# The soft-MoE dispatch stage with its combine-weight transposes moved between the logits products of two batches later

## The chip, the cores and the metric

The kernel runs on one core of a Trainium2 chip. The metric is device time in microseconds (us) of that core for one execution. A core has five engines that run side by side, each with its own instruction queue: TensorE (PE; its weight loads are listed apart as PEld), VectorE (DVE), ScalarE (ACT), GpSimd (POOL) and SyncE (SP, which issues DMAs here). They meet only at semaphores: an instruction waits until a counter has reached a value, and everything behind it in the same queue waits too. TensorE writes its results into PSUM, eight banks of 128 partitions by 512 float32 numbers; DVE and ACT read them there. TensorE's clock is granted at one of two levels, 1.2 or 2.4 GHz; the profile shows the grant as a share, 0.50 or 1.00, or a mean between them over a stretch.

## What is computed

The program is a two-layer model on 16 batches of 153 tokens (25 image patches and 128 text tokens) of width 192. The change lies in one stage of layer 0, the first half of a soft mixture of experts:

```python
logits = jnp.einsum('bld,des->bles', xn, phin)                           # 153 tokens x 32 experts x 32 slots
d_w = jax.nn.softmax(logits, axis=-1)                                    # over the 32 slots of an expert
c_w = jax.nn.softmax(logits.reshape(b, l, E * S), axis=-1)               # over all 1024 slots
slots = jnp.einsum('bld,bles->besd', xn, d_w)                            # used by the experts, the next stage
...
return jnp.einsum('bkd,blk->bld', eo, c_w)                               # two stages later
```

The stage makes `slots`, which stays in SBUF, and `c_w` transposed (slots on partitions, tokens along the row), which goes to memory for the last line.

## The kernel before

The stage is the function `dispatch`. It runs through the 16 batches one after the other, `turn(b, u, k)` being batch b with buffer u = b mod 2. Turn 0 stands by itself, then a loop of seven pairs, then turn 15 and a rest. What each engine does for a batch:

- **TensorE, logits** (line 830): 24 products of 512 columns, 96 rows deep, in rounded float32 with the remainder carried apart, into PSUM banks 0 to 3. Six products add up into each bank.
- **DVE** (720 to 745): maximum over the slots, subtraction into `e`, remainder of the next batch's tokens (`rest`, 711), sums, reciprocals, and the dispatch weights `dw`, which release `dw_ready`.
- **ACT**: rounding of the next batch's tokens (771), the exponential of `e` in place (777), copies of results out of PSUM.
- **POOL** (759): scales `e` in place to the combine weights, after `dw_ready`.
- **TensorE, slots** (843): eight products in float32, each seen in the trace as two weight loads and two products, into banks 4 to 7. ACT copies them out in two steps, `copy_slots(b, 0)` from banks 4 and 5 and `copy_slots(b, 1)` from banks 6 and 7 (lines 785 and 786).
- **TensorE, transposes** (854): the 128 x 1024 combine weights of each of two token tiles are turned in eight blocks of 128 slots, 16 transposes (128 and 25 columns in turn) into banks 4 to 6. ACT copies these to `cwT` (793, three copies) and SP sends `cwT` to memory (675).

TensorE's order inside turn b is logits(b), slots(b-1), transposes(b-1): it computes the logits of a batch while DVE, ACT and POOL still work on the weights of the batch before. Banks 4 to 7 are used by slots and by transposes in turn, so that transposes(b-1) wait for `slots_out` (banks 4 and 5 free; from the seventh block on also bank 6), and slots(b) wait for `cwT_out`, the last of the three copies of transposes(b-1). DVE may overwrite `e` of buffer u only when the transposes of two batches back have read it (`cwT_ps`). The order in each queue is as written out in the functions; nothing is planned by costs. `cwT` has one buffer: `copy_cwT(b)` waits until `store(b-1)` has landed (`cwT_stored`).

Below, one "turn" is the time from the start of one batch's logits to the start of the next one's.

Of the kernel before, what the change touches and what calls it, by code (L numbers as in the profile page):

```python
# [13 lines left out]
B = 16  # L14
# [4 lines left out]
N = NPATCH + NTXT  # L19
# [6 lines left out]
NG = SLOTS // 128  # L26
# [6 lines left out]
TILE_AT = (NPATCH, 0)  # L33
TILE_ROWS = (NTXT, NPATCH)
# [577 lines left out]
def dispatch(nc, t, psum, slotsT):  # L612
# [8 lines left out]
    with ExitStack() as ctx:  # L621
# [3 lines left out]
        ident = sb("ident", [128, 128])  # L625
# [7 lines left out]
        e = sb("e", [128, 2, 2, SLOTS])  # L633
# [18 lines left out]
        def run(eng, turn):  # L652

            turn(0, 0, 0)
            with eng.Fori(0, B // 2 - 1) as pair:
                turn(pair * 2 + 1, 1, pair)
                turn(pair * 2 + 2, 0, pair + 1)
            turn(B - 1, 1, B // 2 - 1)

        @block.sync  # L660
        def _(sp):
            sp.dma_start(ident[:, :], t["ident"]).then_inc(s["consts_in"], 16)
            sp.dma_start(phin[:, :, :], t["ffn_phi"].rearrange("(c p) e s -> p c (e s)", p=DC)).then_inc(s["consts_in"], 16)
            sp.dma_start(scale[:, :], row_bc(t["ffn_scale"], DC)).then_inc(s["consts_in"], 16)

            def load(b, u):
                sp.dma_start(xn[:, u, 0, :], t["xn_dram"][b, NPATCH:N, :]).then_inc(s_in[u], 16)
                sp.dma_start(xn[0:NPATCH, u, 1, :], t["xn_dram"][b, 0:NPATCH, :]).then_inc(s_in[u], 16)

            def load_turned(b, u):  # L670
                sp.dma_start(xnT[:, u, :, :], t["xnT_dram"][b, :, :, :].rearrange("c p n -> p c n")).then_inc(t_in[u], 16)

            def store(b):
                sp.wait_ge(s["cwT_out"], 3 * b + 3)
                sp.dma_start(t["cwT_dram"][b, :, :, :].rearrange("g p n -> p g n"), cwT[:, :, :]).then_inc(s["cwT_stored"], 16)

            for u in range(2):
                load_turned(u, u)
                load(u, u)
            with sp.Fori(0, B // 2 - 1) as pair:  # L680
                for u in range(2):
                    b = pair * 2 + u
                    sp.wait_ge(s["xn_lo"], b + 1)
                    load_turned(b + 2, u)
                    sp.wait_ge(s["slots_ps"], 2 * b + 2)
                    load(b + 2, u)
                    store(b)
            store(B - 2)
            store(B - 1)
            sp.wait_ge(s["cwT_stored"], 16 * B)  # L690
# [73 lines left out]
        def _(act):  # L764
# [30 lines left out]

            def turn(b, u, k):
                following = not isinstance(b, int) or b
                if not (isinstance(b, int) and b == B - 1):
                    round_off(b + 1, 1 - u, k + u)
                if following:  # L800
                    copy_slots(b - 1, 0)
                softmax(b, u)
                if following:
                    copy_slots(b - 1, 1)
                    copy_cwT(b - 1)
            run(act, turn)
            for c in range(2):
                copy_slots(B - 1, c)
            copy_cwT(B - 1)
# [2 lines left out]
        def _(pe):  # L812
# [6 lines left out]
            mm.then_inc(s["norm_ps"], 1)  # L819
            pe.wait_ge(s["phin_ready"], 1)  # L820

            def logits(b, u, k):
                pe.wait_ge(s["xn_lo"], b + 1)
                pe.wait_ge(s["shifted"], b)
                for tile in range(2):
                    at = TILE_AT[tile]
                    for k in range(2):
                        parts = [(c, xp, fp) for xp, fp in ((0, 1), (1, 0), (0, 0)) for c in range(2)]
                        for n, (c, xp, fp) in enumerate(parts):
                            mm = nc.tensor.matmul(psum[:, 2 * tile + k, :], xnTs[:, xp, c, at:at + 128],  # L830
                                                  phins[:, fp, c, k * HALF:k * HALF + HALF], start=(n == 0), stop=(n == len(parts) - 1))
                mm.then_inc(s["logits"], 1)

            def slots(b, u, k):
# [4 lines left out]
                for c in range(2):  # L839
# [4 lines left out]
                                                  dw[0:rows, u, tile, k * HALF:k * HALF + HALF],  # L844
                                                  start=(tile == 0), stop=(tile == 1))
                    mm.then_inc(s["slots_ps"], 1)
                pe.wait_ge(s["cw_ready"], 2 * b + 2)
                pe.wait_ge(s["slots_out"], 2 * b + 1)
                for g in range(NG):
                    if g == 6:  # L850
                        pe.wait_ge(s["slots_out"], 2 * b + 2)
                    for tile in range(2):
                        rows, at = TILE_ROWS[tile], (g % 3) * N + TILE_AT[tile]
                        mm = nc.tensor.transpose(psum[:, 4 + g // 3, at:at + rows],
                                                 e[0:rows, u, tile, 128 * g:128 * g + 128], ident[0:rows, 0:rows])
                mm.then_inc(s["cwT_ps"], 1)

            def turn(b, u, k):
                logits(b, u, k)
                if not isinstance(b, int) or b:  # L860
                    slots(b - 1, 1 - u, k if u else k - 1)
            run(pe, turn)
            slots(B - 1, 1, B // 2 - 1)


def soft_experts(nc, t, psum, slotsT):
# [1698 lines left out]
```

## Time and profile before

| | us |
|---|---|
| median of 3 runs | 2363.63 (2362.41 to 2378.55) |
| the profiled execution's own time | 2361.55 |
| its span, first to last instruction | 2359.9 |
| TensorE busy in the span | 1923.7 (82%) |
| mean granted TensorE clock over the span | 0.818 |
| turns 2 to 15 of the stage, first logits product of turn 2 to that of turn 15 | 294.00 to 553.93, 13 turns of 19.99 on average |

"Span" counts from the first to the last instruction on the chip. The stage lies between 228 and 603 us of it. In the view of engines by stretch, each engine has its busy time in that stretch and the number of its instructions that touch it, and PEclk is the mean granted clock: a stretch half of which ran at either level shows 0.75.

### The profile page before, as it was taken

The numbers are of one execution on the slowest core, as the hardware profiler recorded it, in microseconds if no ns is written. First come the engines' busy times: TensorE is split into PE (matmuls) and PEld (weight loads), VectorE is DVE, ScalarE is ACT, GpSimd is POOL, SyncE is SP. The second block draws the span as 40 slices with busy tenths as digits, with TensorE's granted clock in tenths as the row PEclk, the third lists the DMA queues.
The fourth block names the chain that finished last, engine by engine and source line by source line (L and its number), as shares of the span: only waits on it lengthen the run. The fifth ranks groups of instructions, "written<-read, shape, count | busy, mean of one in ns | idle before, by whom it ended". The sixth has DMA issues, their size and how long they took to land. (4 is left out here: it accounts for less than half of the span.)

```text
span 2359.9 us, 27091 instructions
## 1 busy us (share of the span) xinstructions
PE 1923.7 (82%) x8466; PEld 1433.1 (61%) x8466; DVE 936.5 (40%) x1920; ACT 611.7 (26%) x995; POOL 350.6 (15%) x496
## 2 busy tenths in 40 slices
PE   3995699999599999997885688888826977699991
PEld 2553355554499999996774466666615655466660
DVE  3653655554122222221334665665512335122222
ACT  1000133332344444441001333433303101012220
POOL 0110011111011111111010111111100001622220
PEclk9876788887699999998887666666657996799995
DMA  4222011111344344443663000000046000111112
GB/s 111 58 66 70 4 44 44 42 44 38 91 127 127 128 128 131 129 130 106 185 194 92 18 14 13 20 13 13 15 128 173 0 3 6 52 30 42 43 39 96
DMA packets 196201, 165.54 MB, mean 70 GB/s; under 512 B 27571, under 2 KB 183487, under 8 KB 196116
## 3 DMA queue, kind: packets, MB, share of 16 engines
q1 hardware_dynamic: 175652, 136.68, 20.5%
q0 software_dynamic: 11424, 20.23, 2.6%
q10 hardware_dynamic: 9072, 7.96, 1.2%
q8 instruction: 28, 0.46, 0.1%
q14 instruction: 25, 0.20, 0.0%
HBM read 115.24 MB, written 51.88 MB: 71 GB/s over the span
## 5 line engine op out<-in xcount | busy, mean ns | idle before, releaser
L1032 PE MATMUL banks<-exp_w,exp_hT 128*128 128x192 f32 x1536 | 254.6, 326 | 0.0
L1032 PEld LDWEIGHTS banks<-exp_w,exp_hT 128*128 128x128 f32 x1536 | 251.2, 190 | 2.4
L1020 PE MATMUL banks<-exp_sls,exp_w1s 128*128 128x512 f32 x960 | 232.4, 400 | 13.9 <-DVE exp_sls L983 13.9
L1020 PEld LDWEIGHTS banks<-exp_sls,exp_w1s 128*128 128x128 f32 x960 | 183.0, 192 | 51.2 <-issue 14.6
L969 ACT ACTIVATE exp_hT<-banks,exp_b1T 128x512 f32<-128x512 f32 x192 | 132.1, 688 | 261.2 <-PE banks L1020 261.2
L830 PE MATMUL banks<-dsp_phins,dsp_xnTs 96*128 96x512 f32 x384 | 135.2, 529 | 21.7 <-DVE dsp_phins L707 16.1
L979 DVE TENSOR_TENSOR exp_w1s<-exp_w,exp_w1s 128x768 fp32r<-128x768 f32 x32 | 30.6, 958 | 304.6 <-ACT exp_w1s L959 304.6
L2453 PE MATMUL banks<-ff_wguT,moe_xsT 96*128 x368 | 130.8, 499 | 14.3 <-ACT moe_xsT L2349 14.0
L843 PE MATMUL banks<-dsp_dw,dsp_xn 128*128 128x512 f32 (+3 forms) x256 | 138.3, 653 | 1.6 <-ACT dsp_cwT L793 1.6
L945 POOL DMA_DIRECT2D eo_dram<-exp_eo x128 | 70.7, 553 | 447.3 <-DVE exp_eo L993 436.6
L830 PEld LDWEIGHTS banks<-dsp_phins,dsp_xnTs 96*128 96x128 f32 x384 | 102.2, 271 | 49.7 <-DVE dsp_phins L707 17.0
L1208 PE MATMUL banks<-cmb_eo,cmb_cw 128*128 128x192 f32 x512 | 108.2, 367 | 21.1 <-DMA cmb_h<-h_dram 15.1
L1208 PEld LDWEIGHTS banks<-cmb_eo,cmb_cw 128*128 128x128 f32 x512 | 95.6, 215 | 23.9 <-DMA cmb_h<-h_dram 15.4
L759 POOL TENSOR_TENSOR dsp_e<-dsp_e,dsp_kc 128x1024 f32<-128x1024 f32 x32 | 60.5, 1910 | 300.0 <-DVE dsp_dw L745 300.0
L2453 PEld LDWEIGHTS banks<-ff_wguT,moe_xsT 96*128 96x128 f32 x368 | 66.3, 190 | 61.4 <-issue 24.9
L843 PEld LDWEIGHTS banks<-dsp_dw,dsp_xn 128*128 128x128 f32 (+3 forms) x256 | 33.4, 165 | 95.8 <-issue 94.5
L2404 PE MATMUL banks<-moe_yT,ff_wguT 96*128 96x408 f32 x144 | 58.1, 566 | 30.9 <-DVE moe_hT L2284 30.0
L720 DVE TENSOR_REDUCE dsp_m<-banks 128x64 f32<-128x2048 f32 x16 | 36.7, 2291 | 111.7 <-PE banks L830 111.7
L2308 DVE TENSOR_TENSOR moe_sh<-moe_ssg,banks 128x384 f32<-128x384 f32 x46 | 25.5, 554 | 123.3 <-PE banks L2453 123.3
L1486 POOL TENSOR_TENSOR dec_qb<-dec_qk,dec_sinw 128x96 f32<-128x96 f32 x128 | 53.0, 447 | 130.3 <-ACT dec_qk L1668 130.3
L2184 POOL DMA_INDIRECT eo_dram<-moe_so,moe_goes x46 | 45.1, 981 | 180.5 <-ACT moe_so L2363 150.3
L2006 PE MATMUL banks<-ffn_xrT,ffn_w 96*128 x192 | 70.1, 526 | 1.2 <-issue 1.2
(357 smaller groups left out, 3090.0 us busy)
## 6 DMA issues: line engine op xcount, KB each, us to landing
exp_w<-in_L_ffn_w_dram SPq DMA_DIRECT2D x32, 576.0 KB, 4.4
exp_w<-in_L_ffn_w_dram SPq DMA_DIRECT2D x32, 384.0 KB, 6.0
exp_w<-in_L_ffn_w_dram SPq DMA_DIRECT2D x64, 192.0 KB, 6.7
eo_dram<-exp_eo POOLq DMA_DIRECT2D x128, 96.0 KB, 5.8
cmb_eo<-eo_dram SPq DMA_DIRECT2D x16, 768.0 KB, 6.1
cwT_dram<-dsp_cwT SPq DMA_DIRECT2D x16, 612.0 KB, 4.9
cmb_cw<-cwT_dram SPq DMA_DIRECT2D x16, 612.0 KB, 4.4
cwT_dram<-ffn_blank SPq DMA_DIRECT2D x1, 4508.0 KB, 35.8
```

The costliest lines, as they stand in the source:

```text
L759: nc.gpsimd.tensor_tensor(ev, ev, kc[:, u, tile, :].unsqueeze(2).to_broadcast([128, E0, S0]), ALU.mult).then_inc(s["cw_ready"], 1)
L830: mm = nc.tensor.matmul(psum[:, 2 * tile + k, :], xnTs[:, xp, c, at:at + 128], phins[:, fp, c, k * HALF:k * HALF + HALF], start=(n == 0), ...
L843: mm = nc.tensor.matmul(psum[0:D_ROWS[c], 4 + 2 * c + k, :], xn[0:rows, u, tile, D_AT[c]:D_AT[c] + D_ROWS[c]], dw[0:rows, u, tile, k * HAL ...
L945: pool.dma_start(eo_view[q, bass.ds(e * S0, S0), :, :], eo[S0 * q:S0 * q + S0, u, :, :]).then_inc(stored[u], 16)
L969: nc.scalar.activation(hT[:, u, j, :], psum[:, j, :], ACT.Gelu, bias=b1T[:, bass.ds(e * HJ + j, 1)]).then_inc(s["h_ready"], 1)
L1020: mm = nc.tensor.matmul(psum[:, j, :], w1s[:, wp, 128 * j:128 * j + 128], sls[:, xp, c, :], start=(n == 0), stop=(n == len(parts) - 1))
L1032: mm = nc.tensor.matmul(psum[:, 6 + n, a * D:a * D + D], hT[:, u, j, at:at + 128], w2[:, u, j, :], start=(j == 0), stop=(j == HJ - 1))
L1208: mm = nc.tensor.matmul(psum[:, tile, 0:D], cw[:, u, n, at:at + 128], eo[:, u, n, :], start=(n == 0), stop=(n == NG - 1))
L1486: st = nc.gpsimd.tensor_tensor(dst[:, a, :, :], src[:, a, :, :], sinw[:, tile, a, 8 * k:8 * k + 8].unsqueeze(1).to_broadcast([128, HEADS, ...
L2006: mm = nc.tensor.matmul(psum[:, 2 * j + n, 0:BT], w[:, c, 128 * j:128 * j + 128], xrT[:, c, bass.ds(i * BT, BT)], start=(c == 0), stop=(c ...
L2404: mm = nc.tensor.matmul(psum[:, 2 * j + a, 0:BT], wguT[:, S, a, c, 128 * j:128 * j + 128], yT[:, c, k * BT:k * BT + BT], start=(c == 0), s ...
L2453: mm = nc.tensor.matmul(psum[:, 2 * u + a, 0:F1], xsT[:, u, c, :], wguT[:, bass.ds(e, 1), a, c, :].rearrange("p x f -> p (x f)"), start=(c ...
```

## The change

The 16 transposes of a batch leave the end of turn b+1, behind that batch's slots products, and go into the logits products of turn b+2: after the first 8 of the 24 products stand 8 transposes (blocks 0 to 3), after the next 8 products the other 8 (blocks 4 to 7), then the last 8 products. `turn_cw` is the new function that emits one transpose; before the first of a batch it waits for the combine weights and for both steps of `copy_slots` of that batch. Turns 0 and 1 carry none; after turn 15's slots(14) the transposes of batch 14 stand in one piece, then slots(15), then those of batch 15.

ACT's order follows: `copy_cwT(b-2)` first, then `round_off`, `softmax`, and both `copy_slots(b-1, ...)`, the first of which no longer stands ahead of the exponential. SP stores batch b-2 where it stored batch b. The loop runs over six pairs, with two turns ahead of it and two behind.

```diff
             def turn(b, u, k):
                 following = not isinstance(b, int) or b
+                if not (isinstance(b, int) and b < 2):
+                    copy_cwT(b - 2)
                 if not (isinstance(b, int) and b == B - 1):
                     round_off(b + 1, 1 - u, k + u)
+                softmax(b, u)
                 if following:
                     copy_slots(b - 1, 0)
-                softmax(b, u)
-                if following:
                     copy_slots(b - 1, 1)
-                    copy_cwT(b - 1)
             run(act, turn)
+            copy_cwT(B - 2)
...
+            TURNED = [(g, tile) for g in range(NG) for tile in range(2)]
+
+            def turn_cw(b, u, g, tile):
+                if (g, tile) == TURNED[0]:
+                    pe.wait_ge(s["cw_ready"], 2 * b + 2)
+                    pe.wait_ge(s["slots_out"], 2 * b + 2)
+                rows, at = TILE_ROWS[tile], (g % 3) * N + TILE_AT[tile]
+                mm = nc.tensor.transpose(psum[:, 4 + g // 3, at:at + rows],
+                                         e[0:rows, u, tile, 128 * g:128 * g + 128], ident[0:rows, 0:rows])
+                if (g, tile) == TURNED[-1]:
+                    mm.then_inc(s["cwT_ps"], 1)
...
+                            done += 1
+                            if turning and done in (8, 16):
+                                for g, tile_ in TURNED[done - 8:done]:
+                                    turn_cw(b - 2, u, g, tile_)
...
-                pe.wait_ge(s["cw_ready"], 2 * b + 2)
-                pe.wait_ge(s["slots_out"], 2 * b + 1)
-                for g in range(NG):
-                    if g == 6:
-                        pe.wait_ge(s["slots_out"], 2 * b + 2)
...
             run(pe, turn)
+            for g, tile in TURNED:
+                turn_cw(B - 2, 0, g, tile)
             slots(B - 1, 1, B // 2 - 1)
+            for g, tile in TURNED:
+                turn_cw(B - 1, 1, g, tile)
```

TensorE's queue inside the loop before the change, the second turn of a pair from its logits on. `banks<-dsp_phins,dsp_xnTs` are logits products, `banks<-dsp_dw,dsp_xn` slots products, `banks<-dsp_ident,dsp_e` transposes; REGISTER_ALU rows set up a wait.

```order
L823 REGISTER_ALU
L830 MATMUL banks<-dsp_phins,dsp_xnTs 128x512 x24
L837 REGISTER_ALU
L838 REGISTER_ALU
L843 MATMUL banks<-dsp_dw,dsp_xn 128x512 x4
L843 MATMUL banks<-dsp_dw,dsp_xn 64x512 x4
L847 REGISTER_ALU
L848 REGISTER_ALU
L854 MATMUL banks<-dsp_ident,dsp_e 128x128
L854 MATMUL banks<-dsp_ident,dsp_e 128x25
```

The two transposes at the end stand there eight times over. The same place after the change:

```order
L846 REGISTER_ALU
L854 MATMUL banks<-dsp_phins,dsp_xnTs 128x512 x8
L836 REGISTER_ALU
L839 MATMUL banks<-dsp_ident,dsp_e 128x128
L839 MATMUL banks<-dsp_ident,dsp_e 128x25
...
L854 MATMUL banks<-dsp_phins,dsp_xnTs 128x512 x8
...
L839 MATMUL banks<-dsp_ident,dsp_e 128x25
L854 MATMUL banks<-dsp_phins,dsp_xnTs 128x512 x8
L863 ISA
L865 REGISTER_ALU
L866 REGISTER_ALU
L871 MATMUL banks<-dsp_dw,dsp_xn 128x512 x4
L871 MATMUL banks<-dsp_dw,dsp_xn 64x512 x4
```

The 24 logits products are now three runs of eight, with four pairs of transposes in each of the two gaps; the wait for `slots_out` (L836) stands behind the first eight products, and the slots products of a turn are followed directly by the next turn's logits.

ACT's queue after the change, one turn inside the loop (`dsp_cwT<-banks` are the copies of the transposes, `slotsT<-banks` those of the slots):

```order
L802 COPY dsp_cwT<-banks 128x459 x2
L802 COPY dsp_cwT<-banks 128x306
L778 ISA
L779 REGISTER_ALU
L780 CAST dsp_xnTs<-dsp_xnT 96x306
L786 ACTIVATE dsp_e<-dsp_e 128x2048
L788 ACTIVATE dsp_mg<-dsp_mg 128x64
L791 ISA
L795 ISA
L795 COPY slotsT<-banks 128x32x32
```

The copies of the transposes were the last work of an ACT turn and are now the first, and the first `slotsT` copy has moved from ahead of the exponential to behind it.

## Rows read from the trace of the kernel before

**Rows 1.** The page: busy tenths and granted clock in 40 slices of the span.
```profile
PE   3995699999599999997885688888826977699991
PEclk9876788887699999998887666666657996799995
```

**Rows 2.** Engines by stretch: one turn's logits, slots products and transposes.
```profile
core 0: us, PE busy (x) PEld busy (x) DVE busy (x) ACT busy (x) POOL busy (x), PEclk, DMA share, GB/s
434.06:442.63 8.57, 8.57 (x25) 6.80 (x25) 1.34 (x1) 1.30 (x3) 3.78 (x2) 0.63 0.32 87
442.63:450.74 8.11, 8.11 (x17) 1.83 (x16) 6.26 (x6) 3.41 (x4) 0.00 (x0) 1.00 0.00 0
450.74:454.17 3.43, 3.43 (x17) 2.17 (x17) 3.29 (x7) 2.01 (x2) 0.00 (x0) 0.99 0.13 34
```

**Rows 3.** Timeline of TensorE: first logits products of turn 2 and of turn 15.
```profile
294.00 2.50 PE L830 MATMUL banks<-dsp_phins,dsp_xnTs 96*128 96x512 f32 x5
553.93 1.65 PE L830 MATMUL banks<-dsp_phins,dsp_xnTs 96*128 96x512 f32 x3
```

**Rows 4.** Timeline of the logits' weight loads: nine at the low clock, fourteen at the high.
```profile
296.74 3.74 PEld L830 LDWEIGHTS banks<-dsp_phins,dsp_xnTs 96*128 96x128 f32 x9
358.57 3.20 PEld L830 LDWEIGHTS banks<-dsp_phins,dsp_xnTs 96*128 96x128 f32 x14
```

**Rows 5.** Engines by stretch: where the clock falls and comes back.
```profile
293.80:300.40 6.60, 6.60 (x17) 5.20 (x17) 1.61 (x1) 1.30 (x3) 3.78 (x2) 0.50 0.44 115
300.60:302.60 2.00, 2.00 (x10) 1.63 (x9) 0.00 (x0) 0.00 (x0) 0.00 (x0) 1.00 0.00 0
354.90:358.40 3.50, 3.50 (x9) 2.74 (x10) 1.40 (x1) 1.30 (x3) 1.95 (x2) 0.53 0.27 83
370.15:374.25 4.10, 4.10 (x17) 2.48 (x16) 3.96 (x7) 2.01 (x2) 0.00 (x0) 0.75 0.11 29
```

**Rows 6.** Engines by stretch: the last slots products and the last transposes, one turn each.
```profile
575.65:591.22 15.57, 15.57 (x17) 3.12 (x17) 0.00 (x0) 1.01 (x1) 3.52 (x2) 0.50 0.14 41
591.22:596.36 5.14, 5.14 (x17) 2.87 (x16) 0.00 (x0) 2.01 (x2) 0.00 (x0) 0.50 0.00 0
```

**Rows 7.** Timeline of a turn: DVE's first and last work, slots copies, a load's issue, first transposes.
```profile
402.39 2.29 DVE L720 TENSOR_REDUCE dsp_m<-banks 128x64 f32<-128x2048 f32 x1 [7.28 <-PE banks L830]
407.31 0.47 DVE L711 TENSOR_TENSOR dsp_xnTs<-dsp_xnT,dsp_xnTs 96x306 fp32r<-96x306 f32 x1
410.30 3.76 PE L854 MATMUL banks<-dsp_ident,dsp_e 128*128 128x128 f32 x16
410.50 1.00 ACT L785 COPY slotsT<-banks 64x1024 f32 x1 [1.03 <-PE banks L843]
410.99 0.29 SPq L668 DMA_DIRECT2D dsp_xn<-xn_dram  x1
411.51 1.00 ACT L786 COPY slotsT<-banks 64x1024 f32 x1
412.93 2.28 DVE L745 TENSOR_TENSOR dsp_dw<-dsp_e,dsp_rse 128x2048 f32<-128x2048 f32 x1
```

**Rows 8.** Timeline of the stage's end: last transposes copied, slots products released.
```profile
574.09 1.30 ACT L793 COPY dsp_cwT<-banks 128x459 f32<-128x459 f32 x3 [1.54 <-PE banks L854]
575.62 0.50 PEld L843 LDWEIGHTS banks<-dsp_dw,dsp_xn 128*128 128x128 f32 x2 [1.69 <-issue]
```

**Rows 9.** Stores of the transposed weights: time from issue to landing.
```profile
DMA to landing us min/median/max: 4.6/4.9/5.5
```

**Rows 10.** Timeline and stretches of the stage before: eight transposes, without and with a wait.
```profile
92.06 1.62 PE L519 MATMUL banks<-spk_ident,spk_xn 128*96 128x128 f32 x8
93.70:96.40 2.70, 2.70 (x16) 2.49 (x16) 0.32 (x1) 0.66 (x1) 0.00 (x0) 1.00 0.31 80
97.62 1.66 PE L519 MATMUL banks<-spk_ident,spk_y 128*96 128x128 f32 x8 [1.14 <-DVE spk_spike L417]
99.20:105.90 6.70, 6.70 (x22) 4.08 (x21) 5.02 (x24) 0.66 (x1) 1.64 (x1) 0.50 0.50 142
```

More of the change, by code:

```diff
@@ L654, in run @@
             turn(0, 0, 0)
-            with eng.Fori(0, B // 2 - 1) as pair:
-                turn(pair * 2 + 1, 1, pair)
+            turn(1, 1, 0)
+            with eng.Fori(0, B // 2 - 2) as pair:
                 turn(pair * 2 + 2, 0, pair + 1)
+                turn(pair * 2 + 3, 1, pair + 1)
+            turn(B - 2, 0, B // 2 - 1)
             turn(B - 1, 1, B // 2 - 1)
@@ L679, in _, with step @@
                 load(u, u)
-            with sp.Fori(0, B // 2 - 1) as pair:
-                for u in range(2):
[L682 to L687, printed above, removed]
+            def step(b, u, storing):
+                sp.wait_ge(s["xn_lo"], b + 1)
+                load_turned(b + 2, u)
+                if storing:
+                    store(b - 2)
+                sp.wait_ge(s["slots_ps"], 2 * b + 2)
+                load(b + 2, u)
+            for u in range(2):
+                step(u, u, False)
+            with sp.Fori(0, B // 2 - 2) as pair:
+                for u in range(2):
+                    step(pair * 2 + 2 + u, u, True)
+            store(B - 4)
+            store(B - 3)
             store(B - 2)
@@ L820, in _, with logits @@
             pe.wait_ge(s["phin_ready"], 1)
-            def logits(b, u, k):
+            TURNED = [(g, tile) for g in range(NG) for tile in range(2)]
[8 more added lines that the diff above has]
+                    mm.then_inc(s["cwT_ps"], 1)
+            def logits(b, u, turning):
                 pe.wait_ge(s["xn_lo"], b + 1)
                 pe.wait_ge(s["shifted"], b)
+                done = 0
                 for tile in range(2):
@@ L846, in slots @@
                     mm.then_inc(s["slots_ps"], 1)
-                pe.wait_ge(s["cw_ready"], 2 * b + 2)
-                pe.wait_ge(s["slots_out"], 2 * b + 1)
-                for g in range(NG):
-                    if g == 6:
-                        pe.wait_ge(s["slots_out"], 2 * b + 2)
[L852 to L856, printed above, removed]
             def turn(b, u, k):
-                logits(b, u, k)
+                logits(b, u, not (isinstance(b, int) and b < 2))
                 if not isinstance(b, int) or b:
```

## The prediction

> **What bounds the kernel now.** I read the page's slices first: in the stage (slices 5 to 9, 295 to 590 us) TensorE is busy nine tenths or more, yet its clock is granted only at 0.7 to 0.8 [rows 1]. Then the stretches of one turn [rows 2]: logits, slots products and transposes fill the 20 us without a gap on TensorE, while DVE has work for 10.9 of them (1.34 + 6.26 + 3.29), ACT for 6.7 and POOL for 3.8. A turn takes 19.99 us on average (553.93 less 294.00, over 13 turns) [rows 3], so TensorE is the bound, and its clock is part of the bill. The slots products run at 1.00, the transposes at 0.99, and the logits behind them at 0.63 [rows 2].
>
> What a piece costs at either level: at the high clock 14 weight loads of the logits take 3.20 us, 0.23 each, so 24 products take 5.5 us, and a run of eight 1.84; at the low one nine take 3.74, so about 0.43 each (the last load of a stretch is short), 10.3 us for 24 and 3.4 for eight [rows 4]. Slots: 8.11 us high [rows 2], 15.57 low [rows 6]. Transposes: 3.43 us high [rows 2], 5.14 low [rows 6]. A turn all at the high clock would be 5.5 + 8.11 + 3.43 = 17.0 us; the fall of the clock costs the other 2.95 of the 19.99. A turn all at the low one would be 31.0.
>
> Where it falls: after transposes, each turn. Mostly a full set of 3.43 us had run; in one turn the set that began at 370.15 had a mean clock of 0.75 over its 4.10 us, which is the low level in its second half, so about 2.05 us of transposes behind slots products were enough [rows 5]. TensorE was 100% busy by the profile all that time. Where it comes back: after logits products alone, 6.6 us of them in the first row and 3.5 in another turn [rows 5]. Slots products do not bring it back: at the low clock 15.57 us of them ran to their end at 0.50 [rows 6].
>
> **The change part by part.**
> *Moved transposes.* The same 16 per batch, no fewer; at one clock they cost the same 3.43 us on TensorE wherever they stand. Nothing else on TensorE is removed: there is no idle time of other engines to fill, as the turn has none. So the move pays or costs by what it does to the clock and by the waits it brings.
>
> *A new wait.* The first group asks for the second step of `copy_slots` of the batch whose slots products have just ended. Today TensorE reaches the transposes at 410.30; ACT's copies start at 410.50 and 411.51 and end at 412.51 [rows 7]. An ACT end reaches TensorE 0.23 us later (copies end at 575.39, weight load at 575.62 [rows 8]), so the release comes 2.44 us after the slots products. Ahead of it now stand only eight logits products, 1.84 us at the high clock: TensorE stands still for 0.6 us a turn, with the rest of the logits queued behind it. At the low clock the eight take 3.4 us and the wait vanishes. That ACT takes the first slots copy after the exponential does not delay it: the exponential needs about 7 us from the end of the logits, and the slots products end at 8.1. Between 0 and 0.6 I take 0.6 wherever the clock is high.
>
> *Copies to the slots products.* From the last transpose to the slots products it takes 0.2 us to ACT (as from 410.30 to 410.50 [rows 7]), 1.30 of copies and 0.23 back [rows 8], 1.7 together; the last eight logits products, 1.84 us, cover that by 0.1. Cover gone, it costs up to 1.7 a turn. The store of the batch before must have landed first: the second load's issue ends at 411.28, 1.0 us after the slots products [rows 7], a third load and the store follow, so I estimate its issue at 1.7; landing takes 4.6 to 5.5 [rows 9], so it is there at 7.2 at the latest. The second group ends at 1.84 + 0.6 + 1.7 + 1.84 + 1.7 = 7.7. Covered.
>
> *DVE and POOL.* DVE starts at 402.39, 0.2 us after the logits, and delivers the next remainder at 407.78 and `dw` at 415.21 [rows 7]. The next logits, now directly behind the slots products, start 8.1 us after the last ones end, the remainder is there after 5.6: covered by 2.5. `dw` is used a turn later, covered. POOL's 3.8 us end within 17 us, and the transposes now come a turn later still: covered. `e` is free before the logits that need it are done: nothing.
>
> *End of the stage.* Transposes 14 wait for copies with nothing ahead of them, and so do transposes 15: 2 x 2.4 = 4.8 us, on the path, since the stage ends with the last store.
>
> *The clock.* The trace has no such pattern, so I bound it. Upper bound of what it gives: the clock never falls, 17.0 + 0.6 = 17.6 a turn. Lower bound: it falls and never returns, 31.0. The nearest rows: in the stage before, a group of eight transposes (1.62 us) directly between products left the clock at 1.00; the same eight behind a wait of 1.14 us, with small products after them, were followed by 0.50 [rows 10]. Here the first group has 0.6 of waiting and 1.7 of transposes, 2.3 us without a dense product: above the 2.05 that was enough once [rows 5], below the 2.8 of the spike stage. I take it that the clock falls in nearly every turn, at the first group rather than at the end. It comes back only through an unbroken run of logits, and these are now 3.4 us at the low clock, against the 6.6 or 3.5 that were used [rows 5]; but the last run borders on slots products, which keep TensorE nearly as dense, so I let it return around the start of the slots products, as now. Then a turn is 17.6 + 2.95 = 20.55, that is 0.56 more than now, 7.8 us for 14 turns. In some turns it will come back a run later; I put 0.5 us a turn on that, 7 us more.
>
> The Trainium skill ("TensorE: Matmul & The Clock Gate", part 1, What's actually happening) says that the gate follows how busy the array has recently been and that activity releases it. By that, spreading the transposes among dense products evens the load out and the clock need not fall: the sum would be the first rival's below. The trace agrees only in part: it shows the fall in a TensorE that the profile has at 100%, so transposes count as far less than busy.
>
> **Sum.** 7.8 + 7 + 4.8 = 19.6 us on the profiled execution's own 2361.55: 2381. The median of the runs lies 2.1 above that execution, so I predict 2383 us, 0.8% above 2363.6. A measurement of this kernel tells about 1%, 23.6 us, from no change.
>
> **Rivals.**
> 1. *The clock holds.* For it: the eight transposes between products at 92.06 that cost nothing in clock [rows 10], and a second group here without any wait. Against it: the 0.6 us of standing still ahead of the first group, and the 2.05 us row [rows 5]. Then 14 turns of 17.6 instead of 19.99 save 33.5, the end gives back 4.8: -29 us, 2335. Without the wait also 8 less. The same rule of the skill, read as idle time alone (part 1, HAM oscillation), would give this too, since 0.6 us of idling is little. By that reading the kernel before should not fall at all, and it does [rows 5].
> 2. *The clock falls and stays down.* This is the one on the slow side: no run of logits longer than 3.4 us is left at the low clock, and slots products at the low clock never raised it [rows 6]. It decides once the return is missed at both borders of the slots products; such a turn takes 31.0, 10.5 more than 20.55. Three such turns of 14 give 2415, six 2446, all 2530. For it: only the single 3.5 us row shows a return in so short a run. Against it: the turns begin at the high clock, and one return makes the next turn a good one.
> 3. *The copies become the bound.* If the last eight logits do not cover copies and store, each turn waits up to 1.7 us, 24 us in all: 2407. Against it: 0.1 and 0.5 us of cover by the rows, so that only a part of it could show.
> 4. *The move changes nothing that counts*, the clock pattern and the turn being the same apart from the end: 2368. The order of the queue shows that the pieces do stand apart, so this needs the two effects to cancel.
>
> **Numbers.** Forecast with its neighbours, 2368 to 2400, 0.46 (rival 4 lies in it, rival 3 mostly at its edge, 0.06 more); clock holds or falls in few turns, 0.24; stays down in three turns or more, 0.24. Rival 1 lies below the 1% bound of 2340 in nearly all its cases: faster 0.23. Within 1%, 2340 to 2387: the lower part of the forecast and few of rival 1, 0.37. Slower: the upper part of the forecast, rivals 2 and 3, 0.40. The range takes in rival 1 at its centre with a wait less, 2330, and rival 2 up to five turns, 2435; the likeliest case alone has 2368 to 2400.
>
> **What would show it.** PEclk by stretch of a turn: the forecast has a fall behind the first group and 1.00 again within the slots products; rival 1 has 1.00 throughout and turns of 17.6; rival 2 has slots stretches of 15.6 at 0.50. The wait shows as 0.6 us of idle time before the first transposes, ended by ACT's slots copy; rival 3 as idle time before slots products, ended by a `cwT` copy. The first transposes of the last two batches should start 2.4 us after the slots products. Wrong it would be if the wait were hidden, or if the clock took eight logits products among transposes for enough, either way.

## The result

| | before | after |
|---|---|---|
| median of 4 runs, us | 2363.35 (2362.41 to 2378.55) | 2338.86 (2336.04 to 2344.91) |
| ratio, 95% interval | | 0.9889 (0.9866 to 0.9912) |
| the profiled execution's own time, us | 2361.55 | 2344.91 |
| its span, us | 2359.9 | 2343.3 |
| mean granted clock | 0.818 | 0.833 |

The changed kernel is 1.1% faster, 24.5 us by the medians. The forecast was 2383; the time lies in the range, but on the other side of no change, where the first rival (*the clock holds*, 2335) had put it.

The page of the changed kernel, the two rows that answer to [rows 1]:

```profile
PE   3997499997799999996884788888826977699990
PEclk9777699996899999998896666666557986899995
```

Slices 5 to 8, the inside of the stage, now have 9, 9, 9, 9 where there was 8, 8, 8, 8. Slices outside the stage differ too, where the code is the same. So the span has to be cut at the borders of the stage. Engines by stretch of the kernel before: up to the first logits product, the stage, the rest.

```profile
0.00:259.44 259.44, 169.99 (x638) 108.49 (x639) 131.17 (x344) 21.30 (x36) 21.47 (x21) 0.80 0.27 69
259.44:596.36 336.92, 329.76 (x896) 172.62 (x896) 176.32 (x191) 107.23 (x141) 60.49 (x32) 0.81 0.14 38
596.36:2359.90 1763.54, 1423.98 (x6932) 1152.03 (x6932) 629.04 (x1385) 483.13 (x818) 268.61 (x443) 0.82 0.26 76
```

And of the changed kernel, the same three, with the inside of the stage and then the pieces of one turn (slots products, eight logits, the first eight transposes with the wait ahead of them, eight logits, eight transposes, eight logits), which answer to [rows 2]:

```profile
0.00:268.60 268.60, 179.92 (x638) 113.16 (x639) 131.21 (x344) 21.30 (x36) 21.48 (x21) 0.78 0.26 67
268.60:577.14 308.54, 294.02 (x896) 140.96 (x896) 176.34 (x191) 107.09 (x141) 60.55 (x32) 0.94 0.14 41
577.14:2343.30 1766.16, 1425.24 (x6933) 1152.73 (x6932) 629.07 (x1385) 483.21 (x818) 268.59 (x443) 0.82 0.26 76
...
274.00:545.00 271.00, 262.48 (x833) 128.02 (x832) 171.12 (x185) 100.25 (x133) 56.78 (x30) 0.99 0.15 44
...
395.82:403.89 8.07, 8.07 (x18) 1.79 (x16) 6.57 (x6) 3.40 (x4) 0.00 (x0) 1.00 0.00 0
403.89:406.04 2.15, 2.13 (x9) 1.42 (x8) 2.05 (x5) 1.95 (x2) 0.00 (x0) 1.00 0.20 55
406.04:408.00 1.96, 1.75 (x9) 1.16 (x9) 1.93 (x3) 0.07 (x1) 0.00 (x0) 1.00 0.84 254
407.94:409.89 1.95, 1.95 (x9) 1.56 (x9) 0.57 (x1) 0.00 (x0) 1.24 (x1) 1.00 0.47 136
409.89:411.54 1.65, 1.65 (x9) 0.95 (x7) 0.00 (x0) 0.00 (x0) 1.65 (x2) 1.00 0.00 0
411.54:413.51 1.97, 1.97 (x10) 1.61 (x10) 0.00 (x0) 1.30 (x3) 0.90 (x1) 1.00 0.00 0
```

The stage takes 28.4 us less (336.92 to 308.54): TensorE is busy 35.7 less, at a mean clock of 0.94 for 0.81, and idle 7.4 more (336.92 - 329.76 = 7.2 before, 14.5 now). Every piece of the turn is at 1.00, where the logits had 0.63. What the program does ahead of the stage took 9.2 us longer and what follows 2.6, in unchanged code. In the 14 profiles of this study, all with that same code ahead of the stage, the first logits product starts between 259.4 and 269.4 us, so this is the spread of single executions. The medians, which are over four executions each, differ by 24.5, with an interval from 20.8 to 31.7 by the ratio; the stage's 28.4 lies in it.

The timeline of the changed kernel, in answer to [rows 3], [rows 7] and [rows 8]: the first logits products of turn 2 and turn 15, one turn between them, and the three releases at the end.

```profile
297.51 2.13 PE L854 MATMUL banks<-dsp_phins,dsp_xnTs 96*128 96x512 f32 x8
...
404.08 1.00 ACT L794 COPY slotsT<-banks 64x1024 f32 x1 [0.43 <-PE banks L871]
405.10 1.01 ACT L795 COPY slotsT<-banks 64x1024 f32 x1
405.70 0.42 SPq L677 DMA_DIRECT2D cwT_dram<-dsp_cwT  x1
406.22 1.68 PEld L839 LDWEIGHTS banks<-dsp_ident,dsp_e 128*128 128x128 f32 x8 [0.64 <-issue]
406.25 1.75 PE L839 MATMUL banks<-dsp_ident,dsp_e 128*128 128x128 f32 x8 [0.23 <-ACT slotsT L795]
411.73 1.30 ACT L802 COPY dsp_cwT<-banks 128x459 f32<-128x459 f32 x3 [5.62 <-PE banks L839]
413.51 8.18 PE L871 MATMUL banks<-dsp_dw,dsp_xn 128*128 128x512 f32 x16
...
528.08 2.13 PE L854 MATMUL banks<-dsp_phins,dsp_xnTs 96*128 96x512 f32 x8
...
548.02 4.58 PE L839 MATMUL banks<-dsp_ident,dsp_e 128*128 128x128 f32 x16 [2.20 <-ACT slotsT L795]
554.20 15.64 PE L871 MATMUL banks<-dsp_dw,dsp_xn 128*128 128x512 f32 x16 [1.60 <-ACT dsp_cwT L802]
572.03 5.11 PE L839 MATMUL banks<-dsp_ident,dsp_e 128*128 128x128 f32 x16 [2.20 <-ACT slotsT L795]
```

Thirteen turns from 297.51 to 528.08 are 17.74 us each, 2.25 less than before. The new wait is there (the transposes stand behind the second `slotsT` copy, 0.64 us by the weight loads and 0.23 by the products, whose ends are modelled), and so are two of 2.20 us at the end, where the clock still falls: the last slots products take 15.64 us as before [rows 6].

### The profile page after: what moved, and what is told of

Read it like the earlier page. It is cut to its first block and busy times, and to the rows that moved or that the text cites. A ratio compares the mean times of both kernels' runs of the same rounds, so it can differ in the third digit from the quotient of the medians.

```text
span 2343.3 us, 27049 instructions
## 1 busy us (share of the span) xinstructions
PE 1899.2 (81%) x8466; PEld 1406.8 (60%) x8466; DVE 936.6 (40%) x1920; ACT 611.6 (26%) x995; POOL 350.6 (15%) x496
## 3 DMA queue, kind: packets, MB, share of 16 engines
q1 hardware_dynamic: 175652, 136.68, 20.6%
## 5 line engine op out<-in xcount | busy, mean ns | idle before, releaser
L1230 PE MATMUL banks<-cmb_eo,cmb_cw 128*128 128x192 f32 x512 | 106.8, 363 | 20.7 <-DMA cmb_h<-h_dram 14.8
L854 PE MATMUL banks<-dsp_phins,dsp_xnTs 96*128 96x512 f32 x384 | 104.9, 419 | 21.6 <-DVE dsp_phins L716 16.1
L854 PEld LDWEIGHTS banks<-dsp_phins,dsp_xnTs 96*128 96x128 f32 x384 | 71.6, 196 | 49.9 <-DVE dsp_phins L716 17.4
L871 PEld LDWEIGHTS banks<-dsp_dw,dsp_xn 128*128 128x128 f32 (+3 forms) x256 | 33.4, 165 | 95.9 <-issue 94.5
```

Source lines behind the costliest of these rows:

```text
L871: mm = nc.tensor.matmul(psum[0:D_ROWS[c], 4 + 2 * c + k, :], xn[0:rows, u, tile, D_AT[c]:D_AT[c] + D_ROWS[c]], dw[0:rows, u, tile, k * HAL ...
L1230: mm = nc.tensor.matmul(psum[:, tile, 0:D], cw[:, u, n, at:at + 128], eo[:, u, n, :], start=(n == 0), stop=(n == NG - 1))
```

## The experiments

After the result two things were open: why eight transposes with a wait ahead of them leave the clock up, and whether it was the spacing or the delay by two batches. The theory: the clock falls where a stretch holds too little work of products; standing still counts as nothing, transposes as something but less than products, so that one piece of 16 is too much and two of eight, with products between, are not. Rivals: the number of transposes has nothing to do with it and only idle time counts; the delay alone does it; a piece's length on the clock decides, whatever it is made of; the profile was a lucky execution.

Each ratio below is against runs of the kernel before on the same chip (medians there 2366.57 for the four kernels named e, 2368.19 for f, 2367.7 for g). "Falls" are the turns, of the 14 with transposes among or beside their logits, in which the low clock appears; turns are counted from slots products to slots products. "Stage" is the time from the first logits product to the end of the last transposes in the profiled execution, 336.9 before and 308.5 after the change.

### One piece of sixteen at the place of the first group

```diff
-if turning and done in (8, 16):
-    for g, tile_ in TURNED[done - 8:done]:
+for g, tile_ in TURNED[slice(*{8: (0, 16)}.get(done, (0, 0)))] if turning else ():
```

> All 16 transposes of a batch in one piece behind the first 8 logits products, all else as in the change. Theory A (run length): the clock falls because 0.6 us of waiting and 3.4 us of transposes stand in one run, every turn, and the logits behind it run at 0.5 to 0.7; a turn about 20.5 us instead of 17.74, about 2375 to 2385 us in all. Theory B (what stands ahead: transposes lower the clock only directly behind slots products): the clock holds, a turn stays near 17.7, about 2339 us.

Measured: 2348.47 (2338.65 to 2359.34), ratio 0.9928 (0.9903 to 0.9953); falls in 6 of 14, turns of 17.7 without and 19.2 to 20.5 with a fall; stage 320.6. TensorE's timeline, two turns' transposes at the same place:

```profile
317.65 4.09 PE L839 MATMUL banks<-dsp_ident,dsp_e 128*128 128x128 f32 x16 [0.23 <-ACT slotsT L795]
...
338.15 3.47 PE L839 MATMUL banks<-dsp_ident,dsp_e 128*128 128x128 f32 x16 [0.23 <-ACT slotsT L795]
```

The first set fell to the low clock midway, the second ran through at the high one and the logits behind it too. Wait and place are those of the change; only the size of the piece differs, 6 falls against none. Neither "every turn" nor "never" came.

### The first group waits for the first slots copy alone

```diff
 if (g, tile) == TURNED[0]:
     pe.wait_ge(s["cw_ready"], 2 * b + 2)
+    pe.wait_ge(s["slots_out"], 2 * b + 1)
+if (g, tile) == TURNED[8]:
     pe.wait_ge(s["slots_out"], 2 * b + 2)
```

> The first group of eight waits only for the first slots copy (banks 4 and 5, which are all it writes); the second group waits for the second. Both theories: no wait ahead of the first group, the clock holds, a turn 17.1 instead of 17.74, 14 turns save 8 to 9 us, and the last two sets of transposes start up to 1.7 us earlier each: 2327 to 2332 us. If the copies of the transposes become the bound, less.

Measured: 2335.41 (2324.58 to 2338.25), ratio 0.9857 (0.9819 to 0.9895); no falls, turns of 17.31 to 17.40, stage 300.2. The turn is 0.2 longer and the time 3 us above what was expected. The wait was worth 0.4 a turn, and did not matter to the clock.

### The groups behind four and sixteen logits products

```diff
-if turning and done in (8, 16):
-    for g, tile_ in TURNED[done - 8:done]:
+for g, tile_ in TURNED[slice(*{4: (0, 8), 16: (8, 16)}.get(done, (0, 0)))] if turning else ():
```

> First group behind 4 logits products instead of 8, second still behind 16: the wait ahead of the first group grows from 0.6 to 1.5 us, so 3.2 us pass without a logits or slots product. Theory A: the clock falls in some or most turns, turns of 18.7 where it holds and 20 or more where it falls, 2355 to 2390 us. Theory B: the clock holds, every turn 18.7 (0.9 more), about 2352 us.

Measured: 2386.18 (2384.38 to 2388.87), ratio 1.0087 (1.0055 to 1.0119); falls in all 14, turns of 20.2 to 21.5, stage 351.2. Engines by stretch, the wait, the first group, and the twelve logits behind:

```profile
379.09:380.25 1.16, 0.00 (x2) 0.03 (x1) 1.06 (x6) 1.00 (x1) 0.00 (x0) 1.00 0.50 120
380.25:382.00 1.75, 1.75 (x9) 1.13 (x9) 1.75 (x2) 0.00 (x0) 0.00 (x0) 1.00 0.86 263
381.93:386.30 4.37, 4.37 (x14) 3.28 (x13) 0.58 (x1) 0.00 (x0) 3.65 (x2) 0.63 0.24 65
```

Standing still and transposes together are 2.9 us here, less than the 3.7 (0.2 of standing still, 3.5 of transposes) that passed unharmed in eight turns of the kernel with one piece: the length of the piece alone is not what decides. The place differs too, four logits products ahead instead of eight.

### The first group directly behind the slots products, the second behind twelve logits

The early wait of the second kernel, and:

```diff
 done = 0
+for g, tile_ in TURNED[0:8] if turning else ():
+    turn_cw(b - 2, u, g, tile_)
...
-if turning and done in (8, 16):
-    for g, tile_ in TURNED[done - 8:done]:
+for g, tile_ in TURNED[slice(*{12: (8, 16)}.get(done, (0, 0)))] if turning else ():
```

> First group of eight directly behind the slots products (waiting for the first slots copy alone), second behind 12 logits products; no wait is expected. Theory A: a run of 1.7 us holds the clock wherever it stands, a turn 17.1, about 2328 us. Theory B: the clock falls behind the slots products as it did before the change, a turn 19 to 20, 2355 to 2370 us.

Measured: 2334.73 (2328.44 to 2354.4), ratio 0.9879 (0.9844 to 0.9914); falls in 2 of 14, turns of 17.24 to 17.30 and two of 18.8, stage 301.7. Engines by stretch: a first group and the twelve logits behind it, in a turn that fell and in the next:

```profile
316.60:318.38 1.78, 1.78 (x10) 1.16 (x9) 1.71 (x4) 1.57 (x2) 0.00 (x0) 1.00 0.25 65
318.31:322.70 4.39, 4.39 (x14) 3.31 (x13) 2.84 (x5) 0.51 (x1) 1.30 (x1) 0.63 0.60 171
...
337.14:340.07 2.93, 2.93 (x14) 2.32 (x13) 2.81 (x4) 0.51 (x1) 0.00 (x0) 1.00 0.77 227
```

Eight transposes beside slots products nearly always pass. The kernel above had the same eight with 1.16 us of idle time (and four logits products) ahead and fell every time, so idle time takes part in lowering the clock as well as transposes do.

### One piece of sixteen behind twelve logits, nothing to wait for

The early wait, and:

```diff
-if turning and done in (8, 16):
-    for g, tile_ in TURNED[done - 8:done]:
+for g, tile_ in TURNED[slice(*{12: (0, 16)}.get(done, (0, 0)))] if turning else ():
```

> All 16 transposes in one piece again, but behind 12 logits products and with the wait for the first slots copy alone, so that nothing waits ahead of them: 3.4 us of transposes between logits products. Theory A (the length of the run without a product decides): the clock falls in every turn, as it did before the change with 3.4 us of transposes: turns of 19 to 20, about 2365 us. Theory C (standing still lowers the clock most, transposes only in part, and the denser logits at both sides make up for some of it): it falls in a third of the turns or fewer, turns of 17.3 to 17.8 on average, 2333 to 2343 us.

Measured: 2360.04 (2352.19 to 2369.57), ratio 0.9974 (0.9952 to 0.9997); falls in 10 of 14, four turns of 17.24 and the others 18.7 to 20.4, stage 326.9. Neither expectation came: not every turn fell, but more than a third. Engines by stretch, the 16 transposes and the twelve logits behind them, in two turns one after the other:

```profile
315.04:318.48 3.44, 3.44 (x18) 2.11 (x16) 0.90 (x1) 0.00 (x0) 2.39 (x2) 1.00 0.59 178
318.42:322.86 4.44, 4.44 (x14) 3.51 (x14) 0.00 (x0) 1.30 (x3) 1.45 (x1) 0.62 0.00 0
333.86:337.29 3.43, 3.43 (x18) 2.10 (x16) 1.73 (x1) 0.00 (x0) 1.56 (x1) 1.00 0.61 182
337.22:340.10 2.88, 2.88 (x13) 2.36 (x13) 0.00 (x0) 1.30 (x3) 2.30 (x2) 1.00 0.00 0
```

No idle time stands in these turns, and yet ten fall: idle time alone is not the cause. The same instructions, 19 us apart, had either outcome. What decides between them is not in these rows. The Trainium skill ("TensorE: Matmul & The Clock Gate", part 1, What's actually happening) says that the chip's watch over the activity runs freely, so that where it changes the clock depends on when the work happens to fall. These two turns fit that; no run here varied the moment alone. The falls are not at random either: in the kernel with one piece at eight logits the turns that fall are the 1st, 2nd, 5th, 8th, 11th and 14th of the 14, and the kernel with two batches of delay (two sections on) has the same 14 turn lengths as the kernel before, each within 0.1 us.

### The wait ahead of the logits, with no transposes in it

```diff
 done = 0
+if turning:
+    pe.wait_ge(s["slots_out"], 2 * (b - 2) + 2)
```

> As the change, with the wait for both slots copies of the batch moved ahead of the logits: TensorE stands still for 2.44 us between slots and logits products, with no transposes in that run, and the two groups of eight stand later without any wait. The run without a product is 2.44 us, about as long as the 2.3 us that held the clock in the change. Theory A: the clock holds, a turn is 17.74 less 0.6 plus 2.4, 19.5 us, 14 turns cost 25, about 2365 us. Theory C: standing still for 2.4 us lowers the clock every turn, turns of 20.5 to 22, 2378 to 2400 us.

Measured: 2466.95 (2457.75 to 2471.34), ratio 1.0408 (1.0364 to 1.0451); the low clock in all 14, turns of 21.4 to 33.5, stage 436.0. Engines by stretch: the wait, the eight logits behind it, and a stretch of 47.8 us at the low clock:

```profile
351.38:353.57 2.19, 0.00 (x0) 0.00 (x0) 2.05 (x7) 2.01 (x2) 0.00 (x0) 1.00 0.22 56
353.57:357.14 3.57, 3.57 (x8) 2.73 (x9) 2.22 (x2) 0.00 (x0) 1.21 (x1) 0.51 0.74 207
...
295.60:343.40 47.80, 45.60 (x95) 23.38 (x94) 12.64 (x14) 8.28 (x13) 7.56 (x4) 0.50 0.07 18
```

In three of the turns the clock was low already when the wait came; in the other eleven it fell every time. The changed kernel has 0.2 us of standing still by the products (0.64 by the weight loads) and 1.75 of transposes, 2.0 together, and never fell in 14 turns; but its piece stands behind eight logits products, and this wait directly behind slots products. At that place eight transposes alone, 1.78 us, lowered the clock in 2 of 14 turns (first group directly behind the slots products). And this is the second rival of the prediction at work: runs of eight logits among transposes often fail to bring the clock back, and a turn goes by at the low level, at 33.4 us. The time lies above what was expected. The Trainium skill ("TensorE: Matmul & The Clock Gate", part 1, HAM oscillation) puts such falls down to gaps in which the array is idle. This run agrees in kind only, with a gap of 2.2 us that is shorter than the page's; the kernel before it in this list and the next do not agree, since there transposes without a gap did it.

### Two batches of delay, the sixteen still in one piece behind the slots products

The early wait at the thirteenth transpose instead of the ninth, and:

```diff
 done = 0
+for g, tile_ in TURNED[0:16] if turning else ():
+    turn_cw(b - 2, u, g, tile_)
...
-if turning and done in (8, 16):
-    for g, tile_ in TURNED[done - 8:done]:
-        turn_cw(b - 2, u, g, tile_)
```

> The transposes of two batches back in one piece directly between slots and logits products (waiting for the first copy, and for the second from the thirteenth transpose on): the delay of two batches without the split, TensorE's sequence of products as before the change. Theories A and C: the clock falls each turn as it did before, turns of about 20.0, 2360 to 2368 us. Theory D (the delay itself pays, by taking copies and waits out of the path): turns near 17.3, about 2335 us.

Measured: 2368.38 (2360.47 to 2379.25), ratio 1.0001 (0.998 to 1.0023); falls in all 14, stage 337.0, which is the kernel before to 0.1 us. Engines by stretch, transposes and logits of one turn:

```profile
377.09:381.26 4.17, 4.17 (x18) 2.55 (x17) 4.03 (x7) 2.01 (x2) 0.00 (x0) 0.74 0.51 150
381.19:389.01 7.82, 7.82 (x25) 6.24 (x25) 0.52 (x1) 1.30 (x3) 3.79 (x2) 0.70 0.12 33
```

The delay and the new order of ACT and SP are worth nothing by themselves. Against the fourth kernel, which has eight at the same place instead of sixteen, the falls go from 14 to 2.

### The end of the stage with filler products

The kernel with the early wait, its last two batches' transposes in banks 0 to 2 (so that they need not wait for the second slots copy, nor the last slots products for copies of transposes), those of batch 14 in two groups with logits products between whose results nobody uses:

```diff
+for g, tile in TURNED[0:8]:
+    turn_cw(B - 2, 0, g, tile, 0)
+for n in range(6):
+    nc.tensor.matmul(psum[:, 3, :], xnTs[:, 0, 0, 0:128], phins[:, 0, 0, 0:HALF], start=True, stop=True)
+for g, tile in TURNED[8:16]:
     turn_cw(B - 2, 0, g, tile, 0)
```

> The early wait of the first group, and the end of the stage changed: the last two sets of transposes go into banks 0 to 2, which the logits no longer need, so that they wait for no slots copy and the last slots products wait for no copy of transposes; set 14 stands in two groups of eight with six filler products between them (a logits product into bank 3 that nobody reads). Theory C: nothing stands still at the end, the clock holds through the last slots products, which take 8.2 us instead of 15.6, the last transposes 3.4 instead of 5.1, about 9 to 11 us less than with the early wait alone: 2322 to 2328 us. If the clock falls all the same, about 2334 us.

Measured: 2330.27 (2328.26 to 2332.23), ratio 0.9841 (0.9807 to 0.9874); stage 299.9, against 300.2 with the early wait alone. Engines by stretch: the six fillers, the second group, the last slots products, the last transposes:

```profile
534.94:536.70 1.76, 1.76 (x8) 1.27 (x7) 1.67 (x4) 0.41 (x1) 0.00 (x0) 0.86 0.00 0
536.63:539.18 2.55, 2.55 (x10) 1.32 (x8) 1.22 (x1) 0.00 (x0) 1.19 (x1) 0.50 0.00 0
539.11:554.71 15.60, 15.60 (x17) 3.14 (x17) 0.00 (x0) 2.31 (x4) 2.66 (x2) 0.50 0.14 40
554.71:559.85 5.14, 5.14 (x17) 2.86 (x16) 0.00 (x0) 2.01 (x2) 0.00 (x0) 0.50 0.00 0
```

The clock fell within the fillers, and six were too few to bring it back. The gain of the end did not come.

### Last comparison, on one chip: the change, the early wait, twelve fillers, eight and twelve

The third kernel has twelve fillers where the one above has six; the fourth has eight more ahead of the first group.

> The changed kernel once more, beside its two relatives on one chip. Theory A (eight transposes between logits products leave the clock high, so its turns are all alike): ratio to the kernel before 0.989 as measured, 2337 to 2345 us, clock 1.00 in all turns, turns of 17.7 us. Theory B (the high clock of the first profile was luck, and the clock falls in some turns of other executions): ratio above 0.991 and a profile with two turns or more of 19 us.

Measured: 2343.64 (2331.9 to 2344.26), ratio 0.9893 (0.9867 to 0.9918); no falls in the turns, 17.64 to 17.76 each, stage 308.5 as in the first profile. Engines by stretch, the inside of the stage:

```profile
274.00:545.00 271.00, 262.27 (x830) 127.19 (x828) 172.17 (x185) 100.93 (x134) 56.78 (x30) 0.99 0.16 44
```

The clock was not luck.

> The change with the first group waiting for the first slots copy alone, once more. Theory A (the 0.6 us of idle time before the first transposes is the only difference): 14 turns of 17.3 instead of 17.7 and nothing else, 6 us less than the change, about 2333, turns of 17.3 with no fall. Theory B (less idle time moves only the places at which the clock falls elsewhere in the program): the same as the change within 2 us.

Measured: 2331.1 (2327.87 to 2336.29), ratio 0.9858 (0.9836 to 0.988), which just overlaps that of the change; stage 299.9, 8.6 less: 5.7 in 14 turns of 17.32, 2.4 in the last turn and 2.2 behind it, against 1.7 more ahead of the first slots products.

> The kernel with the filled end, twelve filler logits products instead of six between the two groups of transposes of batch 14. With six, the second group ran half at the low clock, and the last slots products took 15.67 us and the last transposes 5.14. Theory A (what lowered the clock there was too few products between the groups): the clock holds until the last slots products end, these take 8.2 us, the last transposes 3.4 to 4.3; the fillers cost 1.4 us; 7 us less than the early wait alone, about 2326. Theory B (the clock falls at the first group, behind the slots products, whatever stands after it): the last slots products stay at 15.6 us, and the fillers cost 1.4 to 2.8 us: 1 to 3 us above the early wait alone.

Measured: 2317.1 (2314.16 to 2323.28), ratio 0.9801 (0.9778 to 0.9823); stage 292.6, 7.3 less than the early wait alone and than six fillers. Engines by stretch, the twelve fillers, the second group and the last slots products:

```profile
535.72:540.20 4.48, 4.48 (x14) 3.36 (x13) 2.81 (x4) 0.41 (x1) 1.43 (x1) 0.62 0.02 4
540.11:541.90 1.79, 1.79 (x10) 1.03 (x8) 0.00 (x0) 0.00 (x0) 1.79 (x2) 0.97 0.00 0
541.83:550.04 8.21, 8.21 (x18) 1.93 (x17) 0.00 (x0) 2.32 (x4) 0.71 (x1) 1.00 0.26 76
```

The clock fell here too, in the fillers, but twelve products brought it back before the last slots products, which took 8.2 us for 15.6. So the gain of the stage came as expected, by a return and not by a clock that holds. The medians differ by 14.0, twice the stage's gain; the rest lies in unchanged code (in these two profiles 4.5 us ahead of the stage), and why it shows in medians of five is open.

> As the kernel before it in this list, with eight more filler logits products ahead of the first group of batch 14, so that no transposes stand directly behind slots products. Theory A: the clock holds as in the turns, the last slots products take 8.2 us; the start of the last slots products is 1.8 us later than with twelve fillers: about 2328, and if twelve alone do not hold, this one is 5 us better than the early wait alone. Theory B (the end falls for another reason than the spacing): slots products of 15.6 us here too, 2336.

Measured: 2322.31 (2317.93 to 2324.73), ratio 0.9812 (0.9791 to 0.9832); stage 293.0, and no low clock between the first slots products and the last transposes. The fillers cost what the clock saves over the kernel above; the two cannot be told apart. Twelve fillers on the change with the early wait is the best version measured, 2.0% below the kernel before.

## Why the prediction was wrong, step by step

**What bounds the kernel** was right: TensorE, and its clock. In the view by lines, here of the kernel before and then of the changed one (line, operation, number | busy us, mean ns | idle before), the logits pay for nearly all of the gain:

```profile
L843 PE MATMUL banks<-dsp_dw,dsp_xn 128*128 128x512 f32 (+3 forms) x256 | 138.3, 653 | 1.6 <-ACT dsp_cwT L793 1.6
L830 PE MATMUL banks<-dsp_phins,dsp_xnTs 96*128 96x512 f32 x384 | 135.2, 529 | 21.7 <-DVE dsp_phins L707 16.1 <-DVE dsp_xnTs L711 5.6
L854 PE MATMUL banks<-dsp_ident,dsp_e 128*128 128x128 f32 (+1 forms) x256 | 60.7, 302 | 0.0
```

```profile
L871 PE MATMUL banks<-dsp_dw,dsp_xn 128*128 128x512 f32 (+3 forms) x256 | 138.3, 653 | 1.6 <-ACT dsp_cwT L802 1.6
L854 PE MATMUL banks<-dsp_phins,dsp_xnTs 96*128 96x512 f32 x384 | 104.9, 419 | 21.6 <-DVE dsp_phins L716 16.1 <-DVE dsp_xnTs L720 5.5
L839 PE MATMUL banks<-dsp_ident,dsp_e 128*128 128x128 f32 (+1 forms) x256 | 58.4, 289 | 7.4 <-ACT slotsT L795 7.2
```

Logits 30.3 us less, transposes 2.3, slots products the same, 7.4 of waiting added. (Groups that alternate overlap by their modelled ends, so these do not add up to the stage's 28.4.)

**The wait** of 0.6 us was there, 0.64 by the weight loads; taking it away gave 0.4 a turn. **The cover of the copies** was right, with 0.25 us where 0.1 was forecast: they end at 413.03, and an ACT end reaches TensorE 0.23 later, for slots products that start at 413.51. No turn waits for a `cwT` copy; the one such wait of 1.60 stands at the end and was there before [rows 8]. So the third rival did not come. **The store's cover** was right: issued at 405.70, and the next copies at 411.73 did not wait for it. **The end** was forecast at +4.8; it cost 5.4 (from slots products 14 to 15 16.56 us for 13.34, the tail behind 22.9 for 20.7), 4.4 of it two waits of 2.20 and the rest transposes at the lower clock. **A turn at the high clock**, 17.0 and the wait, came to 17.74; without the wait it is 17.32, so the 17.0 was 0.3 short, a run of eight logits taking 1.95 for 1.84.

**The failed step is the clock**: "I take it that the clock falls in nearly every turn, at the first group rather than at the end", 20.55 us a turn and 0.5 on top. It fell in none of 14, in two profiles. The step set 0.6 of waiting and 1.7 of transposes, "2.3 us without a dense product", against one row in which 2.05 us of transposes seemed enough [rows 5]. Two things were wrong in that.
- The row was not a piece of 2.05 us but the first half of one of 16 transposes. Where the clock goes down within a piece does not say how much of it would have been enough: in the kernel with one piece at twelve logits, 16 transposes ran through at 1.00 in turns that fell behind them and in turns that did not.
- Transposes were counted like standing still. The runs speak against that, as far as their places can be compared. Directly behind the slots products, 2.2 us of standing still lowered the clock in all 11 turns that came to it at the high level, eight transposes (1.8 us) in 2 of 14, sixteen in 14 of 14. Among logits, 3.4 us of transposes left 4 of 14 turns unharmed, and 0.2 us of standing still with 3.5 of transposes 8 of 14; 1.16 us of standing still with 1.75 of transposes left none. What the change has, 0.2 (0.64 by the weight loads) and 1.75, lowered it in none. No run sets equal lengths of the two side by side at one place.

The nearer row had been there: eight transposes directly between products left the clock at 1.00 [rows 10]; the other of that group, which fell, had 1.14 us of standing still ahead, and the kernel with 1.16 us repeats it. The sentence that the fall is seen in "a TensorE that the profile has at 100%, so transposes count as far less than busy" holds, since sixteen of them lower the clock with nothing standing still; what the forecast made of it went too far. That they count for more than idle time is what the counts suggest.

Of the rivals, the first holds: 29 us forecast, 28.4 in the stage. That the two lie so close is partly chance: the 14 turns saved 31.7 for 33.5, the end cost 5.4 for 4.8, and 2.1 came ahead of the first slots products, where no transposes stand in either kernel. And the time lies in the forecast's range only because that range took this rival in. The second, which never came here, is what the wait alone shows, at 1.0408. The groups behind four logits products show the case that was forecast, a fall at the first group in every turn and a return ahead of the slots products, at 20.6 us a turn and 1.0087. The fourth, a clock that does as before, is what the delay alone shows, 1.0001.

What stays open: why one of two identical turns falls (one piece among logits), how much each kind of work counts, and how much the place counts, that is, whether slots or logits products stand ahead. By the counts of falls eight transposes in a piece weigh less than sixteen; that idle time weighs more than transposes is argued, not shown, since place or length differs each time.

## What to carry to other kernels

When a full TensorE runs below its full clock, look for the stretch that lowers it, and break it up: the same 256 transposes, all but 32 of them in runs of eight between products instead of sixteen, gave 28 us in one stage without any work removed. Read idle time and weak work apart: with 1.16 us of waiting ahead of the same eight transposes the kernel was slower than before (1.0087). At an end with no products left to put between, fillers whose results are thrown away can pay: twelve logits products, 4.5 us of them, shortened the last slots products by 7.4 us and the stage by 7.3, where six gave nothing.

## What was not expected of the hardware

- Behind the same 16 transposes the mean clock was 0.62 in one turn and 1.00 in the next, 19 us later. A single turn of such a kernel says little. The spread of whole executions does not show it: nine runs of the kernel with one piece at eight logits span 20.7 us, but nineteen of the kernel before, where every turn falls, span 18.3.
- Once down, the clock stayed down for 47.8 us through slots products, transposes and runs of eight logits products, on a TensorE that was busy for 45.6 of them (the wait ahead of the logits).
